# A second, feature-major load of x in place of TensorE transposes, and two PSUM banks in turn for the transposes of the means

### Which function is being tuned?

```python
sums = segment_sum(edge_attr, dst, num_segments=num_nodes)
agg = sums / maximum(counts, 1.0)[:, None]
node_inputs = concatenate([x, agg], axis=-1)        # 50000 x 256
h = relu(node_inputs @ W1 + b1)                     # 256 hidden
y = h @ W2 + b2
x = layernorm(x + y)
# second layer: attention over the edges into each node, its result added to x
x = layernorm(x + attn_layer(x))
```

### What does the change do?

x is also given to the kernel in a feature-major layout, `xTt`, made on the host as a rearrangement of the input. Each group of it is loaded into `xf` (four slots of 256 KB, in the room of `xT` and `aT`), and `x_hi` and `x_lo` are made from `xf` in SBUF. The four transposes of `xn` for each group are gone. `xn` is still loaded, for the addition. The four transposes of `an` go to banks 0 and 1 in turn, and their wait is for the group two before, not one.

```diff
-        xT = sb("xT", [P, 2, GROUP])
-        aT = sb("aT", [P, 2, GROUP])
+        xf = sb("xf", [P, 4, GROUP])
+        xT, aT = xf[:, 0:2, :], xf[:, 2:4, :]
...
             def x_load(g, k):
-                wait(sp, s["n_T"], g - 3)
+                wait(sp, s["n_lo"], g - 3)
+                stand(sp, "gate_sp")
+                sp.dma_start(xf[:, k, :], xTt[bass.ds(g, 1), :, :].rearrange("g f n -> (g f) n")).then_inc(xT_in[k], 16)
                 wait(sp, s["n_z"], g - 3)
                 stand(sp, "gate_sp")
-                sp.dma_start(xn[:, k, :, :], node_rows(x, g)).then_inc(node_in[k], 16)
+                sp.dma_start(xn[:, k, :, :], node_rows(x, g)).then_inc(x_in[k], 16)
...
             def node_act(g, k, _=None):
                 if inside(g, NG):
+                    act.wait_ge(xT_in[k], slot_count(g, k, 16))
+                    wait(act, s["n_h"], g - 1)
+                    nc.scalar.activation(x_hi[:, k % 2, :], xf[:, k, :], ACT.Copy).then_inc(s["n_x_hi"], 1)
                     act.wait_ge(s["n_T"], g + 1)
-                    wait(act, s["n_h"], g - 1)
-                    nc.scalar.activation(x_hi[:, k % 2, :], banks[0][:, :], ACT.Copy).then_inc(s["n_x_hi"], 1)
-                    nc.scalar.activation(a_hi[:, k % 2, :], banks[1][:, :], ACT.Copy).then_inc(s["n_evac"], 1)
+                    nc.scalar.activation(a_hi[:, k % 2, :], banks[k % 2][:, :], ACT.Copy).then_inc(s["n_evac"], 1)
...
                 if inside(z, NG):
                     dve.wait_ge(s["n_y"], z + 1)
+                    dve.wait_ge(x_in[kz], slot_count(z, kz, 16))
...
-                    V.tensor_tensor(x_lo[:, k % 2, :], banks[0][:, :], x_hi[:, k % 2, :], ALU.subtract)
+                    V.tensor_tensor(x_lo[:, k % 2, :], xf[:, k, :], x_hi[:, k % 2, :], ALU.subtract)
...
-                    V.tensor_tensor(a_lo[:, k % 2, :], banks[1][:, :], a_hi[:, k % 2, :], ALU.subtract)\
+                    V.tensor_tensor(a_lo[:, k % 2, :], banks[k % 2][:, :], a_hi[:, k % 2, :], ALU.subtract)\
...
             def node_pe(g, k, _=None):
                 if inside(g, NG):
-                    pe.wait_ge(node_in[k], slot_count(g, k, 32))
-                    wait(pe, s["n_evac"], g)
-                    wait(pe, s["n_lo"], g)
-                    for src, bank in ((xn, 0), (an, 1)):
-                        for j in range(TILES):
-                            i = T.transpose(banks[bank][:, j * P:(j + 1) * P], src[:, k, j, :], ident[:, :])
+                    pe.wait_ge(node_in[k], slot_count(g, k, 16))
+                    wait(pe, s["n_lo"], g - 1)
+                    for j in range(TILES):
+                        i = T.transpose(banks[k % 2][:, j * P:(j + 1) * P], an[:, k, j, :], ident[:, :])
                     i.then_inc(s["n_T"], 1)
```

More of the change, by code:

```diff
@@ L49, with build @@
 NEEDS_FOUND = 21
-def build(nc, x, attrT, dst_tile, next_tile, src_tile, dst_row, prev_row, first_dst, last_dst, w1, b1, w2, b2, qkv_wT, qkv_b, out_wT,
+def build(nc, x, xTt, attrT, dst_tile, next_tile, src_tile, dst_row, prev_row, first_dst, last_dst, w1, b1, w2, b2, qkv_wT, qkv_b, out_wT,
           out_b, ident_c, head_sum_c, out):
@@ L188, in build @@
         node_in = [sem(f"node_in{k}") for k in range(4)]
+        x_in = [sem(f"x_in{k}") for k in range(4)]
+        xT_in = [sem(f"xT_in{k}") for k in range(4)]
         x1_out = [sem(f"x1_out{k}") for k in range(4)]
@@ L1075 @@
     head = np.arange(P) // HD
+    x_np = np.asarray(x)
+    whole = NODES // GROUP
+    x_blocks = np.concatenate([x_np[:whole * GROUP].reshape(whole, GROUP, P), x_np[None, NODES - GROUP:]])
     ins = {
-        "x": x, "attrT": attr_p.reshape(CHUNKS, CHUNK, P).transpose(0, 2, 1),
+        "x": x, "xTt": x_blocks.reshape(NG, P, TILES, P).transpose(0, 3, 2, 1).reshape(NG, P, GROUP), "attrT": attr_p.reshape(CHUNKS, CHUNK, P).transpose(0, 2, 1),
         "dst_tile": dst_p.reshape(ET, P).T, "next_tile": next_p.reshape(ET, P).T, "src_tile": src_p.reshape(ET, P).T,
```

### What does the profiler show before the change?

How to read it: one execution, slowest core, us unless ns; L and a number is a source line. 1 busy time by engine, 2 the same in 40 slices (tenths; PEclk the granted TensorE clock), 3 DMA queues, 4 the chain that set the end, 5 groups by cost and what they waited for, 6 DMA issues and landing times. The chain is left out here.

```text
span 1289.0 us, 25548 instructions
## 1 busy us (share of the span) xinstructions
PE 1058.7 (82%) x5742; PEld 775.2 (60%) x5742; DVE 1053.3 (82%) x3543; ACT 913.1 (71%) x2104; POOL 824.3 (64%) x797
## 2 busy tenths in 40 slices
PE   3667999999999999999995588888777776777662
PEld 2446878888888888888884245554444443444442
DVE  6764788989898989989898288999887888888872
ACT  3664789898898989898988446666565665666482
POOL 2777777767777751212122755777777777777775
PEclk9766999999999999999998789899998999899975
DMA  9999576667777775656564221112211222122111
GB/s 341 366 391 312 165 222 214 226 212 229 226 226 232 223 223 189 199 180 203 179 200 152 71 46 38 42 44 49 50 53 51 53 55 55 50 56 57 53 40 35
DMA packets 111883, 193.54 MB, mean 150 GB/s; under 512 B 35180, under 2 KB 44978, under 8 KB 107348
## 3 DMA queue, kind: packets, MB, share of 16 engines
q1 hardware_dynamic: 81816, 123.37, 30.7%
q0 software_dynamic: 25088, 43.70, 12.2%
q10 hardware_dynamic: 4924, 25.92, 5.1%
HBM read 97.72 MB, written 102.72 MB: 156 GB/s over the span
## 5 line engine op out<-in xcount | busy, mean ns | idle before, releaser
L390 POOL DMA_INDIRECT rows<-table_scratch,gather_i x196 | 197.2, 1006 | 233.9 <-SPq L358 174.6
L390 POOL DMA_INDIRECT attr_sb<-table_scratch,src_idx x196 | 211.6, 1080 | 78.1 <-issue 74.8
L383 POOL DMA_INDIRECT out<-an,out_idx x196 | 216.4, 1104 | 64.1 <-issue 61.1
L383 POOL DMA_INDIRECT table_scratch<-rows,scatter_i x196 | 195.5, 997 | 72.2 <-issue 51.0
L996 PE MATMUL bank<-w_sb,hT 128*128 128x128 f32 x1568 | 201.1, 282 | 0.0
L996 PEld LDWEIGHTS bank<-w_sb,hT 128*128 128x128 f32 x1568 | 182.4, 192 | 22.2 <-issue 22.2
L534 ACT ACTIVATE o<-o,nb,rs 128x128 f32<-128x128 f32 x392 | 160.8, 487 | 0.0
L585 ACT ACTIVATE xT<-bank 128x512 f32<-128x512 f32 x49 | 29.3, 597 | 167.8 <-PE bank L1018 167.8
L549 ACT ACTIVATE hT<-bank,b_sb 128x512 f32<-128x512 f32 x196 | 122.3, 676 | 6.3 <-PE bank L985 6.3
L541 ACT ACTIVATE x<-x,nb,rs 128x128 f32<-128x128 f32 x294 | 123.1, 487 | 2.6 <-DVE nb L745 2.6
L518 ACT ACTIVATE x_hi<-bank 128x512 fp32r<-128x512 f32 x98 | 58.6, 598 | 72.8 <-PE bank L971 67.7
(11 more groups left out here) (140 smaller groups left out, 2778.7 us busy)
## 6 DMA issues: line engine op xcount, KB each, us to landing
xn<-x SPq DMA_DIRECT2D x98, 256.0 KB
an<-table_scratch SPq DMA_DIRECT2D x98, 256.0 KB
table_scratch<-x SPq DMA_DIRECT2D x98, 256.0 KB
out<-o SPq DMA_DIRECT2D x98, 256.0 KB
table_scratch<-mx ACTq DMA_DIRECT2D x24, 1024.0 KB, 10.7
reset_sb<-reset_scratch SPq DMA_DIRECT2D x49, 128.0 KB
an<-attrT SPq DMA_DIRECT2D x6, 1024.0 KB, 9.4
attr_sb<-attrT SPq DMA_DIRECT2D x5, 1024.0 KB, 9.3
```

What stands on the lines that cost most here:

```text
L383: pool.indirect_dma_start(out=target, out_offset=bass.IndirectOffsetOnAxis(ap=index[:, j:j + 1], axis=0), in_=source(j), in_offset=None, b ...
L390: pool.indirect_dma_start(out=target(j), out_offset=None, in_=source, in_offset=bass.IndirectOffsetOnAxis(ap=index[:, j:j + 1], axis=0), b ...
```

### What were the times without the change?

| | |
|---|---|
| median of three runs | 1291.49 us (1290.52 to 1292.84) |
| profiled execution | 1290.89 us, span 1289.0 us |
| TensorE busy | 1058.7 us (82%) |
| VectorE busy | 1053.3 us (82%) |
| ScalarE busy | 913.1 us (71%) |
| GpSimd busy | 824.3 us (64%) |
| DMA | 193.54 MB, mean 150 GB/s |
| mean granted TensorE clock | 0.924 |

### Faster or slower?

Change in run time: -2.9%.

The changed kernel takes 1252.95 us (median of four runs, 1251.29 to 1256.53) against 1291.35 us before. The ratio is 0.9705, with a 95% interval of 0.9682 to 0.9729: 38.4 us, or 3%, faster. The profiled execution took 1256.53 us, the slowest of the four; its span is 1254.7 us.

A forecast was written before the change was run, and what follows sets the result against it. The prediction took TensorE to bound the node stage: a group falls from 5.91 to 5.49 us, so 98 x 0.42 = 41 us come off 1291.5 us, giving 1250.5 us. It predicted 1251 us, range 1244 to 1268 us.

The forecast's parts named there:

- TensorE bounds the node stage, and four transposes cost it 0.44 us: Node stage: TensorE is busy in all of 120 us; removing x's four transposes takes 5.91 us a group to 5.47 us.
- The whole saving reaches the end, as the edge stage starts after the 98 groups: Node stage: the removed transposes lie on the path that sets the end; 98 x 0.42 = 41 us saved.
- VectorE and ScalarE, at 5.44 and 5.29 us a round, just fit: Node stage: the rounds of the next engines without their waits, 0.47 and 0.62 us a group, fit into TensorE's 5.47 us.
- Splitting x ahead of the transposes shortens VectorE's wait: Node stage: ScalarE can round x before the transposes, shortening VectorE's 0.47 us a group wait for the square root; no size given.
- The second bank does little: Transposes of the means: alternating two banks brings little, as TensorE does not wait for the first; no size given.
- 0.02 us a group lost to the coupling of the engines: Node stage: an allowance, with one more semaphore wait for VectorE and ScalarE each, making 5.49 us a group from 5.47.
- A DMA share of 0.97, with waits of little size: Node stage: 0.26 MB more a group makes 1.59 MB, 5.3 us of a 5.49 us round, while the gathers last.
- The feared way to the other side: Node stage: late DMA makes TensorE wait and its clock drop; 6.0 us a group, 1300 us; chance of slower 0.04.

### Why was the prediction right?

The forecast was 1251 us (1244 to 1268); 1252.95 us was measured. **The main cause of the gain is TensorE's time in the transposes of x, 0.44 us in each of 98 groups, in a stage where TensorE has no slack.** With that time put back alone (the means transposed twice, all else of the change kept) a group went from 5.51 us back to 5.91 us and the kernel to 1287.64 us, against 1293.82 us for the kernel before on the same chip. The 6.2 us that stayed are clear of noise; 2.65 us of them are one long round near 175 us that the kernel before has and this one has not.

- *TensorE bounds the node stage, and four transposes cost it 0.44 us.* Right. The price had to be read from the start of one block of weight loads to the next, 504.40 to 504.84 us, that is 0.11 us a transpose. The records say 273 ns each, and 4 x 0.273 x 98 would be 107 us, since matmuls overlap: the records of four start and end within 0.60 us. The Trainium skill ("TensorE: Matmul & The Clock Gate", Part 4: PE-mode transpose) has a 128x128 transpose at about 275 ns in one kernel's context. The 273 ns of the records here, in fp32, agree with it, but that is how long one lasts and not what one costs in a row.
- *The whole saving reaches the end, as the edge stage starts after the 98 groups.* Right: the node stage is 40.1 us shorter. The median of the kernel fell by 38.4 us, and the interval of the ratio leaves that difference to scatter.
- *VectorE and ScalarE, at 5.44 and 5.29 us a round, just fit.* Right. ScalarE waits 10.1 / 58 = 0.17 us a group, so its round is 5.34 us, and VectorE's rows name (2.8 + 1.0 + 0.4) / 58 = 0.07 us of waits, so 5.44 us. When both were made lighter the group stayed at 5.51 us.
- *Splitting x ahead of the transposes shortens VectorE's wait.* It happens, but it is not what shortens the round. With the transposes of x left out and the split kept behind those of the means, a group also took 5.51 us.
- *The second bank does little.* Right: with one bank the time was 1252.35 us and the group 5.51 us. TensorE waited for the bank in one round past the start, for 1.6 us, where a load of x came late.
- *0.02 us a group lost to the coupling of the engines.* This term was mis-sized, and of another kind. A group takes 5.51 us and not 5.49: the loss is 0.04 us, all of it in TensorE's twelve products, which went from 2.93 to 2.97 us. The last two of the 97 rounds between the first and the last group's bias products hold no transposes, so the account of the node stage is 95 x (0.44 - 0.04) = 38.0 us, and 0.2 us from the last round. The one long round near 175 us gives back 1.8 us more (2.65 us over before, 0.82 us after). The sum is 40.0 us, for 40.1 us measured. The forecast had 98 x 0.42 = 41 us. That it lies so near is partly luck: the loss was twice the allowance, 2 us too little, and the 1.8 us from the long round stood nowhere in it.
- *A DMA share of 0.97, with waits of little size.* The share was 0.92 at 285 GB/s, which makes 310 GB/s when full and not the 300 worked out. The forecast gave as its reason that the loads are issued a whole group or more ahead. `xf` is issued a median of 5.8 us ahead of its use, about one round, and 4.4 us at the least; `xn` was issued only 3.9 us ahead of the transposes in the kernel before. The waits are small in the change, but the load is not free everywhere: added alone to the kernel before, it made that 0.4% slower (1299.64 us), mostly in rounds near 128 to 180 us in which the transposes waited for `xn`. Near 175 us the lateness is one of order: eight loads for the edge stage stand ahead of the load of x in SyncE's queue and take some 6 us to issue (166.16 to 172.50 us in the changed kernel). In the changed kernel the transposes no longer wait for any load of x, and the late load reached TensorE as 0.6 us.

The feared way to the other side, loads that come late and a falling clock, did not show beyond that one load: the granted clock is 1.00 from 160 to 600 us. The Trainium skill ("DMA: Bandwidth & Descriptors", Bandwidth) puts what the HBM gives each core near 358 GB/s when both cores that share it are streaming, and the ceiling of the fabric at 435 GB/s. The 285 GB/s of the node stage are under both; the fullest slice of the page moved 404 GB/s, above the first figure and under the second.

### What carries over to other kernels?

When one engine is busy in all of a steady round, what taking work off it brings is the step in its own queue from one block to the next (0.44 us here, of which 0.40 us arrived), up to the round of the next engine. That round is the period less the waits in its rows: 5.91 - 0.62 = 5.29 us for ScalarE by the kernel before, 5.34 us by the changed one. Moving layout work to the DMA engines paid here, where the load was issued about a round ahead of its use (5.8 us) and the bound engine dropped a wait for a load: the same traffic cost 0.4% where TensorE still waited for x. A load can be late though the DMA engines keep up, when other loads stand ahead of it in the issuing queue. A spare PSUM bank brings nothing where the wait it removes was never the last.

### What did the runs show of the hardware that was not expected?

The twelve fp32r products of 512 columns of a group take 2.93 us where eight transposes stand in each round and 2.97 us where four do, at a granted clock of 1.00 in both. It held in the steady rounds of all eight kernels:

| kernel | transposes a group | added load | products, us | median group, us |
|---|---|---|---|---|
| before | 8 | no | 2.93 | 5.91 |
| before, load added | 8 | yes | 2.93 | 5.91 |
| before, ScalarE and VectorE lighter | 8 | no | 2.93 | 5.91 |
| changed, means transposed twice | 8 | yes | 2.93 | 5.91 |
| changed | 4 | yes | 2.97 | 5.51 |
| changed, one bank | 4 | yes | 2.97 | 5.51 |
| changed, ScalarE and VectorE lighter | 4 | yes | 2.97 | 5.51 |
| before, x not transposed | 4 | no | 2.97 | 5.51 |

So neither the added DMA traffic, nor the place x is split from, nor the layernorm work of the other engines makes the difference. In steady rounds it goes with the number of transposes, and so with the length of the round; no run tells these two apart. But it is not the share of products in the round alone. The last round of the changed kernel that has these products holds no transposes, and ScalarE and VectorE round no next group in it. The products are 58% of it, against 54% of a steady round, and yet they take 650.46 - 647.53 = 2.93 us again:

```profile
647.53 0.19 PEld L989 LDWEIGHTS bank<-x_hi,w_hi 128*128 128x128 f32 x1
...
650.46 0.09 PEld L996 LDWEIGHTS bank<-bias,ones 3*128 3x128 bf16 x1 [0.35 <-issue]
```

In the other seven kernels the products of this last round take 2.93 or 2.94 us too. Why, the runs don't show, and it stays open.
